# A graph layer on one core: the first two row groups share the column tiles, the first tile's x2 products are plain fp32, GpSimd has no work

**Profiler page.** One profiled execution on the slowest core, in us unless ns is written; L12 is line 12 of the kernel. 1 busy time (PEld: TensorE's weight loads), 2 busy tenths in 40 slices (PEclk: granted clock), 3 DMA queues, 4 the chain that ended last, 5 costly groups with the idle time before them and its releaser, 6 DMA issues.

```text
span 420.7 us, 4813 instructions
## 1 busy us (share of the span) xinstructions
PE 407.3 (97%) x1732; PEld 325.6 (77%) x1732; DVE 250.5 (60%) x316; ACT 171.8 (41%) x156; POOL 41.5 (10%) x27
## 2 busy tenths in 40 slices
PE   6988799999999999999999999999999999999997
PEld 2666667888888888888888888888888888888882
DVE  4999979466456673466464664566734664646403
ACT  4645346364236434334343642354343343435101
POOL 0879760000000000000000000000000000000000
PEclk9999999999999999999999999999999999999999
DMA  7996447456643383526824567433745259140100
GB/s 243 406 410 219 170 171 261 194 200 209 240 171 129 106 298 145 199 101 217 290 69 170 199 172 277 167 129 106 270 174 199 100 208 303 64 174 0 50 2 25
DMA packets 15128, 76.12 MB, mean 181 GB/s; under 512 B 1936, under 2 KB 2192, under 8 KB 7312
## 3 DMA queue, kind: packets, MB, share of 16 engines
q1 hardware_dynamic: 12672, 71.84, 46.9%
q10 hardware_dynamic: 2448, 4.20, 3.2%
HBM read 73.93 MB, written 2.10 MB: 181 GB/s over the span
## 4 chain that ended last, share of the span: by engine, by line
PE 84%; DVE 9%; issue 3%; DMA 1%; ACT 1%; POOL 1%; SPq 0%; DVEq 0%; ACTq 0%; POOLq 0%
PE acc_x L487 36%; PE acc_h L487 36%; PE layer_ps L528 7%; DVE feat_lo L418 3%; PE merge_ps L528 2%; DVE adj_lo L363 2%; DMA adj_raw<-adj_tiles 1%; PE layer_ps L563 1%; DVE stats L374 1%; DVE half_quot L395 1%; POOL x_norm L227 1%; DVE variance L381 1%; DVE mean_var L379 0%; DVE w_lo L448 0%; ACT adj_hi L237 0%
## 5 line engine op out<-in xcount | busy, mean ns | idle before, releaser
L336 DVE TENSOR_TENSOR adj_lo<-adj_raw,adj_hi 128x2048 fp32r<-128x2048 f32 x56 | 127.6, 2290 | 24.6 <-ACT adj_hi L237 24.6
L237 ACT ACTIVATE adj_hi<-adj_raw 128x2048 fp32r<-128x2048 f32 x56 | 105.4, 1909 | 36.6 <-issue 31.5
L487 PE MATMUL acc_h<-adj_hi,feat_hi 128*128 128x512 f32 x256 | 101.1, 395 | 4.0 <-DVE feat_lo L418 4.0
L487 PE MATMUL acc_x<-adj_hi,feat_hi 128*128 128x512 f32 x256 | 101.1, 395 | 3.1 <-ACT adj_hi L247 2.5
L487 PE MATMUL acc_x<-adj_hi,feat_lo 128*128 128x512 f32 x256 | 100.5, 393 | 0.0
L487 PE MATMUL acc_h<-adj_hi,feat_lo 128*128 128x512 f32 x256 | 100.4, 392 | 0.0
L343 DVE CAST act_hi<-act_full 128x512 fp32r<-128x512 f32 x56 | 23.8, 425 | 100.4 <-ACT act_full L273 63.7
L487 PE MATMUL acc_x<-adj_lo,feat_hi 128*128 128x512 f32 x256 | 71.0, 396 | 2.2 <-DVE adj_lo L363 2.2
L273 ACT ACTIVATE act_full<-layer_ps,bias 128x512 f32<-128x512 f32 x42 | 29.0, 689 | 102.8 <-PE layer_ps L528 102.6
L487 PE MATMUL acc_h<-adj_lo,feat_hi 128*128 128x512 f32 x256 | 68.5, 389 | 0.0
L487 PEld LDWEIGHTS acc_h<-adj_hi,feat_hi 128*128 128x128 f32 x256 | 48.6, 190 | 16.9 <-issue 6.9
(11 more groups left out here) (54 smaller groups left out, 185.7 us busy)
## 6 DMA issues: line engine op xcount, KB each, us to landing
adj_raw<-adj_tiles SPq DMA_DIRECT2D x61, 1024.0 KB, 4.9
x_raw<-x SPq DMA_DIRECT2D x16, 256.0 KB, 7.5
adj_raw<-adj_tiles SPq DMA_DIRECT2D x4, 512.0 KB, 8.5
x_res<-x_t ACTq DMA_DIRECT2D x8, 256.0 KB, 3.8
y_t<-y_sb ACTq DMA_DIRECT2D x7, 256.0 KB, 2.6
adj_raw<-adj_tiles SPq DMA_DIRECT2D x4, 256.0 KB, 6.3
w_raw<-weights_t SPq DMA_DIRECT2D x1, 512.0 KB, 11.8
y_t<-y_sb ACTq DMA_DIRECT2D x2, 128.0 KB, 1.8
```

The source lines that it names most:

```text
L237: act.activation(adj_hi[:, t % RING, :], adj_raw[:, t % RING, :], ACT.Copy).then_inc(adj_hi_done, 1)
L336: dve.tensor_tensor(adj_lo[:, t % RING, :], adj_raw[:, t % RING, :], adj_hi[:, t % RING, :], ALU.subtract).then_inc(adj_lo_done, 1)
L487: mm = pe.matmul(acc[b][:, :], feat[:, b, kb * P:(kb + 1) * P], rows, start=(kb == 0 and not lo_tile and feat is feat_hi), stop=(kb == KBS ...
```

**Starting point.**

| | before |
|---|---|
| three runs | 421.75, 422.31, 422.87 us |
| median | 422.31 us |
| span of the profiled execution | 420.7 us |
| TensorE products, busy | 407.3 us (97%) |
| VectorE, busy | 250.5 us (60%) |
| ScalarE, busy | 171.8 us (41%) |
| GpSimd, busy | 41.5 us (10%) |
| TensorE's granted clock, mean | 0.999 |

**Computes.**

```python
h = jnp.maximum(_layernorm(x, axis=-1), 0.0)          # x: 4096 x 128, fp32
def _cxin_conv(x, a, eps, W, b):                      # a = adj: 4096 x 4096, fp32
    ax = a @ x
    h = ax + (1.0 + eps[0]) * ax
    for i in range(3):
        h = jax.nn.relu(h @ W[i].T + b[i])
    return h
out1 = _cxin_conv(h, adj, eps1, W1, b1)
out2 = _cxin_conv(x2, adj, eps2, W2, b2)
x = x + (jnp.concatenate((out1, out2), axis=1) @ Wm.T + bm)
```

**Change tried.** Row groups 0 and 1 go through the column tiles together, so the ring sees sixteen tiles, even ones of group 0 and odd ones of group 1, and each of the two groups has its own two banks. For the first column tile of both groups the x2 products take x2 and the adjacency as they landed, in plain fp32, without a split. GpSimd's work (the low part of x2, the normalization) goes to VectorE. Both groups' layers run between the tiles of group 2, with a second set of activation buffers that lies over the staging buffers of x and x2. Later groups are as before; a group's layers now use one pair of banks in place of two alternating pairs.

```diff
+            def native_x2(s):
+                pe.wait_ge(x2_landed[0], 16)
+                for k, n, early in pieces(s):
+                    pe.wait_ge(*((adj_landed[s], 16) if early is None else (early_landed[early], 16)))
+                    for kb in range(k, k + n):
+                        mm = pe.matmul(acc[s][X2][:, :], x2_raw[:, 0, kb * P:(kb + 1) * P],
+                                       adj_raw[:, s, kb * ROWS:(kb + 1) * ROWS], start=(kb == 0), stop=False)
+                mm.then_inc(native_done, 1)
...
+            def pair_h(s):
+                t = s // 2
                 pe.wait_ge(h_hi_done, t + 1)
                 pe.wait_ge(h_lo_done, t + 1)
+                pe.wait_ge(adj_hi_done, s + 1)
+                add_blocks(s % 2, H, t, s % RING, 0, KB_TILE, False, True, False)
+                pe.wait_ge(adj_lo_done, s + 1)
+                add_blocks(s % 2, H, t, s % RING, 0, KB_TILE, True, False, True).then_inc(tile_used, 1)
...
             for t in range(TILES):
-                aggregate_first(t)
+                for s in (2 * t, 2 * t + 1):
+                    if s < NATIVE:
+                        native_x2(s)
+                    else:
+                        pair_x2(s)
+                for s in (2 * t, 2 * t + 1):
+                    pair_h(s)
             pe.wait_ge(w_lo_done, 1)
+            for t in range(TILES):
+                aggregate(2, t)
+                for s in (A, B):
+                    if 1 <= t < 1 + LAYERS:
+                        layer(s, 0, t - 1)
+                    if t == 1 + LAYERS:
+                        merge(s, 0)
```

VectorE's part of the first stage, where `normalize` also does the subtraction and multiplication that GpSimd did:

```diff
+            first = pieces(0)
+            split_piece(0, *first[0])
             for k in range(KB_TILE):
                 node_stats(0, k)
             variances(0)
+            split_piece(0, *first[1])
+            normalize(0, lambda k: split_piece(0, *first[2]) if k == 0 else None)
+            split_piece(0, *first[3])
+            split_piece(1, *pieces(1)[0])
             split_h(0)
+            split_piece(1, *pieces(1)[1])
+            split_x2(0)
+            split_x2(1)
             for k in range(KB_TILE):
                 node_stats(1, k)
             variances(1)
             for t in range(1, TILES):
+                split_pair_tile(2 * t)
+                normalize(t, lambda k: node_stats(t + 1, k) if t + 1 < TILES else None)
+                if t + 1 < TILES:
+                    variances(t + 1)
+                split_pair_tile(2 * t + 1)
                 split_h(t)
+                if t + 1 < TILES:
+                    split_x2(t + 1)
```

More of the change, by code:

```diff
@@ L28 @@
 LN_EPS = 1e-5
-POOL_FROM = 1
+NATIVE = 2
 WARM = 8
 X2, H = 0, 1
+A, B = 0, 1
 def gnn_kernel(nc, adj_tiles, x, x2, x_t, weights_t, biases, eps, out_t):
@@ L39, in gnn_kernel @@
     MATS = 2 * LAYERS + 2
+    PAIR = 2 * TILES
     PIECES = {0: KB_TILE, 1: 2, 2: 2}
-    EARLY = [(t, p) for t, n in PIECES.items() for p in range(n - 1)]
+    EARLY = [(s, p) for s, n in PIECES.items() for p in range(n - 1)]
     EVACS = 2 * (LAYERS + 1)
-    assert x.shape == (P, KBS * P) and GROUPS * ROWS == x_t.shape[1] and TILES % RING == 0
+    LAST = GROUPS - 2
+    assert x.shape == (P, KBS * P) and GROUPS * ROWS == x_t.shape[1] and TILES % RING == 0 and STAGE == 4
     with ExitStack() as ctx:
@@ L84, in gnn_kernel @@
         agg_scale = sb("agg_scale", [P, 2])
[L86 to L95, removed]
+        BR = 4 * 2 * ROWS
+        act_hi = [sb("act_hi", [P, 2, ROWS], F32R), over_stage("act_hi_b", [P, 2, ROWS], 0, F32R)]
+        act_lo = [sb("act_lo", [P, 2, ROWS], F32R), over_stage("act_lo_b", [P, 2, ROWS], BR, F32R)]
+        act_full = [sb("act_full", [P, 2, ROWS]), over_stage("act_full_b", [P, 2, ROWS], 2 * BR)]
+        x_res = [sb("x_res", [P, ROWS]), over_stage("x_res_b", [P, ROWS], 3 * BR)]
+        y_sb = [sb("y_sb", [P, ROWS]), over_stage("y_sb_b", [P, ROWS], 3 * BR + BR // 2)]
+        acc = [[bank("acc_x2"), bank("acc_h")], [bank("acc_x2_b"), bank("acc_h_b")]]
+        layer_ps = [[bank("layer_x2"), bank("layer_h")], [bank("layer_x2_b"), bank("layer_h_b")]]
+        merge_ps = [layer_ps[A][X2], layer_ps[B][X2]]
         HALVES = (slice(0, ROWS // 2), slice(ROWS // 2, ROWS))
-        last_merge_ps = [merge_ps[:, HALVES[0]], layer_ps[1][X2][:, HALVES[1]]]
+        last_merge_ps = [acc[B][X2][:, HALVES[0]], acc[B][H][:, HALVES[1]]]
         adj_landed = [sem(f"adj_landed{s}") for s in range(RING)]
@@ L114, in gnn_kernel @@
         early_lo_done = sem("early_lo_done")
+        native_done = sem("native_done")
         tile_used = sem("tile_used")
@@ L155, in uses, with pieces @@
             return g * (TILES // RING) + t // RING + 1
-        def pieces(t):
-            n = PIECES.get(t, 1)
-            return [(p * KB_TILE // n, KB_TILE // n, EARLY.index((t, p)) if p < n - 1 else None) for p in range(n)]
+        def pieces(s):
+            n = PIECES.get(s, 1)
+            return [(p * KB_TILE // n, KB_TILE // n, EARLY.index((s, p)) if p < n - 1 else None) for p in range(n)]
         block = ctx.enter_context(nc.Block())
@@ L183, in _ @@
             load_x2(0)
[L184 to L187, removed]
+            for s in range(PAIR):
+                if s >= 2 and s % 2 == 0:
+                    load_x2(s // 2)
+                    load_x(s // 2)
+                for k, n, early in pieces(s):
+                    if s >= RING:
+                        sp.wait_ge(adj_lo_done, s - RING + 1)
+                    if RING <= s < RING + NATIVE:
+                        sp.wait_ge(native_done, s - RING + 1)
                     cols = slice(k * ROWS, (k + n) * ROWS)
-                    sp.dma_start(adj_raw[:, t % RING, cols], adj_tiles[0, t, :, cols]).then_inc(
-                        adj_landed[t % RING] if early is None else early_landed[early], 16)
-                    if t == 0 and k == 0:
+                    sp.dma_start(adj_raw[:, s % RING, cols], adj_tiles[s % 2, s // 2, :, cols]).then_inc(
+                        adj_landed[s % RING] if early is None else early_landed[early], 16)
+                    if s == 0 and k == 0:
                         load_x(0)
-                if t == RING - 1:
+                if s == RING - 1:
                     sp.dma_start(eps_sb[:, :], eps.to_broadcast([P, 2])).then_inc(small_landed, 16)
@@ L196, in _ @@
                     sp.dma_start(w_raw[:, :], weights_t).then_inc(w_landed, 16)
[L197 to L200, removed]
+            with sp.Fori(2, GROUPS) as g:
                 for t in range(TILES):
                     load_tile(g, t)
[L205 to L228, removed]
         @block.scalar
@@ L237, in split_tile, with split_piece, split_pair_tile @@
                 act.activation(adj_hi[:, t % RING, :], adj_raw[:, t % RING, :], ACT.Copy).then_inc(adj_hi_done, 1)
-            def split_piece(t, k, n, early):
+            def split_piece(s, k, n, early):
                 if early is None:
-                    act.wait_ge(adj_landed[t % RING], 16 * uses(0, t))
+                    act.wait_ge(adj_landed[s % RING], 16 * uses(0, s))
                 else:
                     act.wait_ge(early_landed[early], 16)
-                if t >= RING:
-                    act.wait_ge(tile_used, t - RING + 1)
+                if s >= RING:
+                    act.wait_ge(tile_used, s - RING + 1)
                 cols = slice(k * ROWS, (k + n) * ROWS)
-                act.activation(adj_hi[:, t % RING, cols], adj_raw[:, t % RING, cols], ACT.Copy).then_inc(
+                act.activation(adj_hi[:, s % RING, cols], adj_raw[:, s % RING, cols], ACT.Copy).then_inc(
                     adj_hi_done if early is None else early_hi_done, 1)
+            def split_pair_tile(s):
+                for piece in pieces(s):
+                    split_piece(s, *piece)
             def split_x2(c):
@@ L271, in take_layer @@
[L271 to L274, removed]
+                    act.wait_ge(tile_used, used_count)
+                act.activation(act_full[s][:, b, :], acc[s][b][:, :], ACT.Copy,
+                               scale=agg_scale[:, b:b + 1]).then_inc(act_full_done[s], 1)
@@ L276, in rows, with take_layer, load_residual @@
+            def take_layer(s, v, i, b):
+                act.wait_ge(layer_done[s], v * (2 * LAYERS) + (2 * i + b + 1))
+                act.activation(act_full[s][:, b, :], layer_ps[s][b][:, :], ACT.Relu,
+                               bias=layer_bias(i, b)).then_inc(act_full_done[s], 1)
             def rows(g):
                 return bass.ds(g * ROWS, ROWS)
[L279 to L284, removed]
+            def load_residual(s, g):
+                act.dma_start(x_res[s][:, :], x_t[:, rows(g)]).then_inc(res_in_y_out[s], 16)
@@ L287, in _, with store @@
+            def store(s, v, g):
+                act.wait_ge(y_done[s], v + 1)
+                act.dma_start(out_t[:, rows(g)], y_sb[s][:, :]).then_inc(res_in_y_out[s], 16)
             act.wait_ge(act_scratch_set, 1)
```

(196 more changed lines are left out.)

99 lines of the change are left out of this document (42 added, 57 removed).

**Predicted.** TensorE was taken as the bound: start 8.4, pairs 87.1, plain products 1.5 and stalls 4.5 end at 101.5 us; later groups 300.8 and the end 10.8 give a 413.1 us span, 1.6 more for the median: 414.7, range 411.0 to 418.5.

**Outcome.** Run time went down by 2.3%.

The kernel after takes 412.64 us (412.18 to 412.83) against 422.35 us for the kernel before in the same rounds: a ratio of 0.9772, 95% interval 0.976 to 0.9783, 9.7 us less. The profiled execution has a span of 411.1 us against 420.7.

A forecast was written before the change was run, and what follows sets the result against it.

The forecast's parts named there:

- The mechanism: First stage: two row groups share VectorE's feature work, about 9.1 us against TensorE's 10.9 us a pair, so TensorE sets the time.
- the stall at the start: First two pairs: TensorE stalls while VectorE makes the first h and the second pair, estimated at 4.5 us.
- the pair stage: Groups 0 and 1 together, eight pairs of column tiles: forecast to end at 101.5 us.
- the groups after it: From group 2 to the last group: 300.8 us, with both earlier groups' layers hidden under group 2's tiles.
- the end: After the last group: forecast to stay at 10.8 us.
- VectorE's load in the pair stage: Adjacency splits, normalization, h and x2 splits and small statistics for each pair: some 9.1 us.
- the strongest way to the other side: VectorE stays slow without GpSimd, 12.1 us a pair; group 1's layers don't hide; about 428 us; slower given 0.03.
- plain fp32 products: First column tile of both groups: eight at 6.9 us replace 24 split ones at 5.4, 1.5 us more.
- the pure products: TensorE's products for the eight pairs of groups 0 and 1, without stalls: 87.1 us.
- Stalls before: Group 0 of the kernel before, ending at 65.6 us: 13.7 us of TensorE stalls, all made by VectorE.
- The rest of the sum: After groups 0 and 1: 300.8 us to the last group's end, then 10.8 us to the kernel's end.

**Why the prediction was right.**

The forecast was 414.7 us, faster, in a range of 411.0 to 418.5; measured were 412.64 us against 422.35. The mechanism held; of the sum's terms the stall at the start was too large. The span was 411.1 us against 413.1 forecast: the pair stage was 2.4 us shorter and the groups after it 0.3, and the end took 0.7 us of that back.

- **The cause: pairing alone.** The forecast was that with two row groups on each column tile TensorE becomes the limit of the first stage, since VectorE prepares each chunk of features once for twice the products. With pairing alone, GpSimd at work and the first tile's products split as before, the kernel took 411.59 us: the whole gain. VectorE went from 6.57 us a tile against 5.44 us of products to 9.03 us a pair against 10.9 us.

- **GpSimd's absence.** I had put VectorE's load in the pair stage at 9.1 us; without GpSimd it was 8.18: from start to start the two adjacency splits took 4.41, the normalization 1.01, the two feature splits 1.21 and the small statistics 1.55 in place of about 2. Taken alone, in the unpaired kernel, giving GpSimd's work to VectorE took 5.1 us off (416.98 against 422.1), as VectorE fell from 6.57 to 5.96 us a tile, with the h split at 0.69 us in place of 1.78. Paired, it is worth nothing (411.59 us with GpSimd, 411.67 without, both with split products in the first tile): 9.03 and 8.18 us both lie under 10.9. The two gains remove the same waits and don't add up. That VectorE would keep its slow pace without GpSimd, at 12.1 us a pair, the strongest way to the other side, was wrong. Nor did 12.1 us follow from the row it named: an h split of 1.51 us is 0.82 more than 0.69, and twice that makes 9.1 into 10.7, still under 10.9.

- **The step that failed: the stalls of the first two pairs, 4.5 us.** That was an estimate without a row. Together with 1.5 us for plain fp32 products it made 6.0 us over the pure products, and the pair stage was to end at 101.5 us. It ended at 99.14 us in the first profile, 3.6 us over, and at 98.08 us in another execution of the same kernel, 2.6 us over. In the first there was no wait for VectorE at all: TensorE was at the plain products until 17.5 us, from 8 to 14 us at a granted clock of 0.50, and VectorE's first h, ready at 14.5 us, was there before they ended. In the other execution the plain products ended at 14.9 us, and VectorE's lag showed as one wait of 1.2 us for the adjacency split of the second pair. So the stall measured 0 to 1.2 us, not 4.5. Nor do the two costs simply add up: 2.6 us less of plain products brought the stage's end forward by only 1.1 us, because the wait came up in their place. And that wait goes back to a transfer, which the forecast did not have: VectorE had itself stood idle for 1.6 us until the second chunk of x landed at 21.3 us.

- **Stalls before: partly mis-assigned.** I gave all of group 0's 13.7 us over pure products to VectorE. The view of waits names 6.2 us of waiting for VectorE (4.0 for the h split, 2.2 for the adjacency split), 1.0 us for ScalarE after 8.4 us and 0.5 us at the end. Some 3 us of the other 6.0 are TensorE's own pace: its first products start 0.43 us apart until 16.6 us and 0.23 us after that, 16 products with 0.2 us more each. Most of the remaining 3 us are the same eleven waits again: from start to start they cost TensorE 10.1 us, where the view counts 7.8 us of idle time. This did not hurt the forecast, since the start of the new kernel was summed afresh.

- **The rest of the sum held.** From the end of the pair stage to the end of the last group 300.5 us against 300.8 forecast: the layers of both groups hide within group 2, and TensorE waits for nothing there. The end took 11.5 us against 10.8, outside the products, which are the same. With GpSimd's program put back into the paired kernel it took 10.8 us again, and without it 11.4 to 11.7 in three other runs; what makes the difference was not isolated.

- **The plain products** were forecast to cost 1.5 us of TensorE's time. Replacing them with split ones, GpSimd out, gave 411.67 us against 411.76 for the unchanged kernel (the kernel before took 422.1 and 421.9 in the rounds of each): no difference. Whether they gain a few tenths is open.

**What to carry to other kernels.**

Where one engine prepares an operand that many later products use, and the consumer waits for it in the first pass alone, give each prepared piece more products: two row groups in one pass took 10.5 us off, where speeding up the preparing engine alone took 5.1. Before two remedies are added up, ask whether they remove the same wait; here 5.1 and 10.5 us together were still about 10.4. A stall and a slow stretch estimated at the same place of a kernel's start overlap in part, so they are not to be added up: here 2.6 us less of slow products gave 1.1 us. And what the preparing engine itself waits for, here the second chunk of x at 21.3 us, belongs in the estimate of a stall.

**What the runs showed of the hardware.**

**GpSimd and VectorE hold each other up for whole instructions.** Beside GpSimd's elementwise work the h split (128 x 512, two tensors in) took 1.78 us in place of 0.69, and the variance step on 128 x 4 elements averaged 0.64 in place of 0.17, while the statistics stayed at 0.27 to 0.28. The timeline of the kernel before shows what they wait for (POOL is GpSimd, whose spans are rough):

```profile
30.71 2.28 DVE L363 TENSOR_TENSOR adj_lo<-adj_raw,adj_hi 128x2048 fp32r<-128x2048 f32 x1
30.73 3.42 POOL L214 TENSOR_TENSOR feat_lo<-x_raw,feat_hi 128x512 fp32r<-128x512 f32 x1
32.91 1.78 DVE L418 SCALAR_TENSOR_TENSOR feat_lo<-x_norm,feat_hi 128x512 fp32r<-128x512 f32 x1
34.10 1.49 POOL L223 TENSOR_TENSOR act_full<-x_raw,mean_var 128x512 f32<-128x512 f32 x1
34.88 0.73 DVE L395 SCALAR_TENSOR_TENSOR half_quot<-variance,root_inv 128x4 f32<-128x4 f32 x1
```

GpSimd's x2 split starts just behind VectorE's adjacency split, which ends at 32.99 us, and ends 1.16 us after it, at 34.15. The h split, started meanwhile, ends 0.54 us after that, at 34.69; GpSimd's next instruction 0.90 us later, at 35.59; and VectorE's step on 128 x 4 elements at 35.61. Each finishes only once the other's instruction before it has ended, so the h split's 1.09 us more are spent on the rest of GpSimd's instruction. With pairing, the second adjacency split of a pair took 3.13 us in the same way, and the first, which started ahead of GpSimd's instruction, 2.28. The Trainium skill, "SBUF — State Buffer", section "SBUF: two separate sides", calls the port pair that VectorE and GpSimd share "an exclusive lock, not a bandwidth split", which the one that starts first holds for its whole instruction. These rows agree.

**The start of TensorE differs from execution to execution.** In one profile of the kernel after, three plain products took 5.49 us (1.83 us each) from 8.25 us on, at a granted clock of 0.50, which is the lower level (1.2 GHz), after TensorE had been idle from 6.57 to 8.25 us; the four behind them took 3.77 us. In another the first two took 3.82 us from 5.74 us on, TensorE was not idle between its plain products, and the last four took 3.60. About 1 us of the difference reached the end of the pair stage (99.14 against 98.08). The Trainium skill, "TensorE: Matmul & The Clock Gate", section "Part 1: The HAM clock gate", says that the count of slow matmuls at a kernel's start varies from run to run; these two profiles agree.

**The clock column did not always tell the pace.** In the run with pairing alone the column gives 1.00 from the first microsecond, but the timeline's products start 0.43 us apart up to 11.5 us and 0.23 us apart from 12.59:

```profile
10.24 0.63 PE L524 MATMUL acc_x<-adj_hi,feat_lo 128*128 128x512 f32 x1
10.66 0.63 PE L524 MATMUL acc_x<-adj_lo,feat_hi 128*128 128x512 f32 x1
11.09 0.63 PE L524 MATMUL acc_x<-adj_hi,feat_hi 128*128 128x512 f32 x1
...
12.59 0.40 PE L524 MATMUL acc_x_b<-adj_hi,feat_hi 128*128 128x512 f32 x1
12.82 0.39 PE L524 MATMUL acc_x_b<-adj_hi,feat_lo 128*128 128x512 f32 x1
13.05 0.39 PE L524 MATMUL acc_x_b<-adj_hi,feat_hi 128*128 128x512 f32 x1
```

The trace has no record of the granted clock there before 12.43 us, so the 1.00 ahead of it is no reading. In the repeated run of the kernel after the first record stands at 9.88 us, and the products are slow until about then. At a kernel's start the distance between products is the surer reading.

**A plain fp32 product costs as much as four of the products that a split is made of.** It took about 0.9 us at full pace against 0.227 us (2.72 us for 12), so a split product in three terms is a quarter cheaper on TensorE. The Trainium skill, "FP8 and Floating Point Precision", section "TensorE Precision Notes", gives four passes for true fp32; the ratio of the two durations agrees.
